# Moving the Down scaling off VectorE, and reordering slots, head and tail, in a fused state-space scan and gated FFN

### What is the reference?

```python
A = -jnp.exp(A_log)                                  # 512 channels x 16 states
xp = jnp.einsum('bld,rd->blr', x, x_proj_w)          # dt_in (16), B (16), C (16)
dt = jax.nn.softplus(jnp.einsum('blr,dr->bld', dt_in, dt_proj_w) + dt_proj_b)
dA = jnp.exp(dt[..., None] * A)
dBx = dt[..., None] * B[:, :, None, :] * x[..., None]
def step(h, inp):
    dA_t, dBx_t, C_t = inp
    h = dA_t * h + dBx_t
    return (h, jnp.einsum('bdn,bn->bd', h, C_t))
y = scan(step) + D * x
x = layernorm(x + y)
g = einsum(x, gate_wq * gate_scale[:, None]); u = einsum(x, up_wq * up_scale[:, None])
out = layernorm(x + einsum(silu(g) * u, down_wq * down_scale[:, None]))
```

### What was edited?

The product of Down for units 0 to 6 is no longer scaled out of PSUM by VectorE (`scaled`). ScalarE copies it to `yb` (`copy_down`), GpSimd multiplies it there by the scale (`scale_down`), and then adds the residual as before. On GpSimd `dBx` of slot 1's turn now stands ahead of the `pow` (`rstd_1`), and `h_last` is kept for two states at a time. VectorE's product `pair_h` stands directly behind the scan, ahead of the two adds. The tables of tiles, gates, casts, products, Down, softplus and the second LayerNorm are new. In the head, TensorE has 5 warm-up matmuls in place of 8, D and x_tok are loaded once x_chan has arrived, the B rows go out ahead of the Down scale and the first weights, D + 1 is made on GpSimd, the zero of E is written one step earlier and `row_peak` stands behind the first scan. In the tail, the last chunk of Down is made in two halves of 256 columns in two PSUM banks, and VectorE finishes each half by itself (`last_halves`); one `keep_warm` is gone.

```diff
@@ -26,10 +26,7 @@
 AXX = mybir.AxisListType.X
 
 
-TILES_AT = {2: (("U", 2), ("U", 3), ("U", 6)), 3: (("U", 7), ("G", 0), ("G", 1)), 4: (("G", 2), ("G", 3), ("G", 4)),
-            5: (("G", 5), ("G", 6), ("G", 7)), 6: (("G", 8), ("G", 9), ("G", 10)), 7: (("G", 11), ("G", 12), ("G", 13)),
-            8: (("U", 10), ("U", 11), ("U", 0)), 9: (("U", 1), ("U", 4), ("U", 5)), 10: (("U", 8), ("U", 9), ("U", 12)),
-            11: (("U", 13),)}
+TILES_AT = {2: (('U', 2), ('U', 3), ('U', 6)), 3: (('U', 7), ('G', 0), ('G', 1)), 4: (('G', 2), ('G', 3), ('G', 4), ('G', 5)), 5: (('G', 6), ('G', 7)), 6: (('G', 8), ('G', 9), ('G', 10), ('G', 11)), 7: (('G', 12), ('G', 13)), 8: (('U', 10), ('U', 11), ('U', 0), ('U', 1)), 9: (('U', 4), ('U', 5), ('U', 8), ('U', 9)), 11: (('U', 12),), 12: (('U', 13),)}
 
 LAST_TILES_AT = {3 + p: (("G", 2 * p), ("G", 2 * p + 1)) for p in range(PAIRS)}
 for p in range(PAIRS):
@@ -38,7 +35,7 @@
 
 BY_POOL = (1, 3, 5)
 
-DOWN_AT = {12: (0, 7), 13: (7, 18), 14: (18, 29), 15: (29, 40), 16: (40, 56)}
+DOWN_AT = {12: (0, 5), 13: (5, 24), 14: (24, 37), 15: (37, 40), 16: (40, 56)}
 
 XP_AT = {(0, 1): 1, (0, 10): 2}
 XP_AT.update({(q - 2, 0): q for q in range(3, NU)})
@@ -47,19 +44,22 @@
 DT_AT.update({(q - 2, 2): q for q in range(3, NU)})
 SOFTPLUS_AT = {(0, 4): 1}
 SOFTPLUS_AT[0, 13] = 2
-SOFTPLUS_AT.update({(q - 2, 13): q for q in range(3, NU)})
+SOFTPLUS_AT.update({(q - 2, 15): q for q in range(3, NU)})
 
 CONVERT_AT = (0, 1, 2, 6, 7, 8, 9, 10, 11, 14, 15, 16, 16)
 
-PLUS_AT = {2: 0, 3: 1}
+DOWN_COPY_AT = {14: 0, 16: 1}
+DOWN_SCALE_AT = {16: 0, 17: 1}
+
+PLUS_AT = {1: 0, 3: 1}
 LN2_AT = {6: 0, 7: 1}
-RSTD2_AT = {7: 0, 8: 1}
-NORM2_AT = {8: 0, 9: 1}
+RSTD2_AT = {8: 0, 9: 1}
+NORM2_AT = {12: 0, 13: 1}
 
 IDLE_AT = tuple((r, s) for r in (NU - 2, NU - 1) for s in (0, 2))
 
 UP_ORDER = (1, 3, 5, 0, 2, 4, 6)
-ORDER = (1, 3, 0, 2, 5, 4, 6)
+ORDER = (3, 1, 0, 2, 5, 4, 6)
 
 
 def order_of(q):
...
@@ -195,8 +196,8 @@
             "ln1_st", "ln1_mv", "ln1_nm", "ln1_rstd", "ln1_nmr", "x2_set", "x2T_ps", "xh_set", "xl_set")
         gate_ps, up_ps, g_set, silu_set, h_set, up_sb, hq_set, hh_set, hl2_set = sems(
             "gate_ps", "up_ps", "g_set", "silu_set", "h_set", "up_sb", "hq_set", "hh_set", "hl2_set")
-        down_ps, ds_done, y_set, ln2_st, ln2_mv, ln2_nm, ln2_rstd, ln2_nmr, out_set = sems(
-            "down_ps", "ds_done", "y_set", "ln2_st", "ln2_mv", "ln2_nm", "ln2_rstd", "ln2_nmr", "out_set")
+        down_ps, ds_done, y_mul, y_set, ln2_st, ln2_mv, ln2_nm, ln2_rstd, ln2_nmr, out_set = sems(
+            "down_ps", "ds_done", "y_mul", "y_set", "ln2_st", "ln2_mv", "ln2_nm", "ln2_rstd", "ln2_nmr", "out_set")
         stage_in = [sem(f"stage_in{i}") for i in range(NST)]
 
         block = ctx.enter_context(nc.Block())
@@ -317,11 +318,12 @@
             sp.dma_start(ident[:], identity).then_inc(id_in, 16)
             sp.dma_start(gs_sb[:], gs).then_inc(scale_in, 16)
             sp.dma_start(us_sb[:], us).then_inc(scale_in, 16)
+            sp.wait_ge(xc_in[0], 16)
             sp.dma_start(D1[:], Dw.to_broadcast([P, D])).then_inc(D_in, 16)
             load_tok(0)
+            rows_out(0)
             sp.dma_start(ds_bc[:], dscale.to_broadcast([P, D])).then_inc(dsc_in, 16)
             load_weights(0)
-            rows_out(0)
             for m in range(1, 4):
                 b_pair(m)
             load_weights(1)
@@ -330,7 +332,7 @@
             load_tok(1)
             load_weights(3)
             for r, scans, ffn, ends, setup in rounds():
-                for s in range(NS if r <= NU else 13):
+                for s in range(NS):
                     if scans and s % 2 == 0 and r * 8 + s // 2 + 4 < 8 * NU:
                         b_pair(r * 8 + s // 2 + 4)
                     for i, at in enumerate(CONVERT_AT):
@@ -435,8 +437,20 @@
                     if stop:
                         last.then_inc(down_ps, 1)
 
+            def down_last():
+
+                q = NU - 1
+                ps = fill("down", q, 1)
+                for half, to in ((0, ps[:, 0:D // 2]), (1, E[:, 0, 0, :])):
+                    d0 = half * D // 2
+                    for part in (0, 1):
+                        for t in range(OT):
+                            last = nc.tensor.matmul(to, hp[:, part, t, P:2 * P], wd16[:, t, d0:d0 + D // 2],
+                                                    start=(part == 0 and t == 0), stop=(part == 1 and t == OT - 1))
+                    last.then_inc(down_ps, 1)
+
             pe.wait_ge(warm_set, 1)
-            for i in range(8):
+            for i in range(5):
                 nc.tensor.matmul(F[1][:, 0:TU], warm[:, 0:P], warm[:], start=True, stop=True)
             pe.wait_ge(xw_in, 16)
             project_x(0, H[0])
@@ -466,9 +480,9 @@
                     if 0 <= j < NS * NU:
                         h_to_tok(j, 0)
                         h_to_tok(j, 1)
-                    if ends and s + NS in DOWN_AT:
+                    if ends and r <= NU and s + NS in DOWN_AT:
                         down(r - 2, *DOWN_AT[s + NS])
-                    if r == NU and s in (0, 2):
+                    if r == NU and s == 2:
                         keep_warm()
                     if ffn and s == 1:
                         x2_to_chan(r - 1, 0)
@@ -488,8 +502,11 @@
                     if ffn:
                         for kind, t in tiles_at(r, s):
                             tile(kind, r - 1, t)
-                    if ffn and s in DOWN_AT:
+                    if ffn and s in DOWN_AT and r < NU:
                         down(r - 1, *DOWN_AT[s])
+                    if r == NU and s == NS - 1:
+                        down(r - 1, 0, 2 * OT)
+                        down_last()
 
         @block.scalar
         def _(act):
@@ -575,6 +592,11 @@
                 act.wait_ge(*product_done(q, p))
                 nc.scalar.copy(hp[:, 0, 2 * p:2 * p + 2, :], hf[:, p]).then_inc(hh_set, 1)
 
+            def copy_down(q, c):
+                act.wait_ge(down_ps, 2 * q + c + 1)
+                wait(act, out_done[2 * (q % 2) + c], 16 * (q // 2))
+                nc.scalar.copy(yb[:, q % 2, c, :], F[bank("down", q, c)][:]).then_inc(ds_done, 1)
+
             def norm2(q, c):
                 act.wait_ge(ln2_nmr, 2 * q + c + 1)
                 nc.scalar.activation(yb[:, q % 2, c, :], yb[:, q % 2, c, :], ACT.Identity, bias=nmr2[:, c:c + 1],
@@ -585,10 +607,10 @@
                     act.wait_ge(stage_in[i % NST], 16 * (i // NST + 1))
                     nc.scalar.copy(CH[i][1], place(i, CH[i][1])).then_inc(w_conv, 1)
 
-            GATES_AT = {4: (0, 1), 5: (2,), 6: (3,), 7: (5,), 8: (6,)}
+            GATES_AT = {4: (0,), 5: (1, 2), 6: (3,), 7: (5, 6)}
             GATES_FIRST_AT = {7: 4}
             UPS_AT = {3: 1, 4: 3, 9: 5}
-            CAST_AT = {8: (1,), 9: (3, 0), 10: (2,), 12: (5, 4), 13: (6,)}
+            CAST_AT = {8: (3,), 9: (1, 0), 11: (2, 5), 12: (4, 6)}
             SILUS_AT = {6: 0, 10: 1}
 
             act.dma_start(xw[:], xproj.rearrange("(k p) r -> p k r", p=P)).then_inc(xw_in, 16)
@@ -646,6 +668,10 @@
                         gates(r - 1, s - 3, ACT.Silu)
                     if scans and ffn and s in SILUS_AT:
                         silus(r - 1, SILUS_AT[s])
+                    if ffn and scans and s in DOWN_COPY_AT:
+                        copy_down(r - 1, DOWN_COPY_AT[s])
+                    if ends and r <= NU and s + NS in DOWN_COPY_AT:
+                        copy_down(r - 2, DOWN_COPY_AT[s + NS])
                     if ends and s in NORM2_AT:
                         norm2(r - 2, NORM2_AT[s])
                     if ffn and scans and s in CAST_AT:
@@ -670,7 +696,8 @@
                 pool.wait_ge(scan_done, j + 1)
                 q, n = j // NS, j % NS
                 wait(pool, carry_set, q)
-                nc.gpsimd.tensor_scalar(h_last[:, :, n], h[:, j % 4, :, TU - 1], 1.0, None, ALU.mult).then_inc(hl_set, 1)
+                nc.gpsimd.tensor_scalar(h_last[:, :, n - 1:n + 1], h[:, j % 4 - 1:j % 4 + 1, :, TU - 1].rearrange("p l k -> p k l"),
+                                        1.0, None, ALU.mult).then_inc(hl_set, 2)
 
             def first_product(q):
                 pool.wait_ge(dt_set, 2 * q + 2)
@@ -724,8 +751,13 @@
                 pool.wait_ge(ln2_rstd, n)
                 nc.gpsimd.tensor_tensor(nmr2[:, c:c + 1], nm2[:, c:c + 1], rstd2[:, c:c + 1], ALU.mult).then_inc(ln2_nmr, 1)
 
+            def scale_down(q, c):
+                pool.wait_ge(ds_done, 2 * q + c + 1)
+                pool.wait_ge(scales_set, 1)
+                nc.gpsimd.tensor_tensor(yb[:, q % 2, c, :], yb[:, q % 2, c, :], ds_bc[:], ALU.mult).then_inc(y_mul, 1)
+
             def plus_x2(q, c):
-                pool.wait_ge(ds_done, 2 * q + c + 1)
+                pool.wait_ge(y_mul, 2 * q + c + 1)
                 nc.gpsimd.tensor_tensor(yb[:, q % 2, c, :], yb[:, q % 2, c, :], acc[:, q % 3, c, :], ALU.add).then_inc(y_set, 1)
 
             def product(q, p):
```

(68 more changed lines are left out.)

### What did one profiled run look like?

The page is one execution under the profiler, slowest core; times in us unless marked ns, Lnnn a source line. Parts: engine busy times, 40 slices in busy tenths (PEclk is TensorE's granted clock), DMA queues, the critical chain, the costliest instruction groups (busy, mean ns, idle before and its releaser), DMA issues.

```text
span 596.9 us, 10613 instructions
## 1 busy us (share of the span) xinstructions
PE 510.9 (86%) x3535; PEld 381.1 (64%) x3535; DVE 538.4 (90%) x620; ACT 453.6 (76%) x896; POOL 482.6 (81%) x430
## 2 busy tenths in 40 slices
PE   6656689879997999979997999979998889879995
PEld 4444458754786559754786559745786469755872
DVE  3999988799999999999999999999999999998233
ACT  4898967986789948995889948995699648981341
POOL 2898759697999979997999979997999977992140
PEclk9665668999999899999999999999999999989998
DMA  6978212101221112111221012110112101000000
GB/s 207 377 265 314 90 38 88 28 27 36 72 72 54 35 37 77 67 55 36 72 72 63 27 37 72 41 62 22 37 37 72 31 23 37 37 0 1 1 37 36
DMA packets 22921, 41.71 MB, mean 70 GB/s; under 512 B 3265, under 2 KB 7617, under 8 KB 22866
## 3 DMA queue, kind: packets, MB, share of 16 engines
q1 hardware_dynamic: 21776, 40.85, 20.5%
q10 hardware_dynamic: 1090, 0.17, 0.2%
HBM read 36.68 MB, written 4.33 MB: 69 GB/s over the span
## 4 chain that ended last, share of the span: by engine, by line
PE 35%; ACT 33%; issue 14%; DVE 12%; POOL 3%; DMA 2%; SPq 0%; DVEq 0%; ACTq 0%; POOLq 0%
ACT psE L500 14%; PE psF L380 13%; PE psH L368 9%; PE psF L433 5%; DVE acc L820 5%; ACT L500 4%; ACT sg L554 3%; DVE h L806 3%; PE psF L388 2%; ACT sg L561 2%; ACT L561 2%; ACT hp L576 2%; DVE stage L863 2%; PE psF L404 2%; ACT L528 2%
## 5 line engine op out<-in xcount | busy, mean ns | idle before, releaser
L693 POOL TENSOR_TENSOR dBx<-u_chan,Bb 128x1024 f32<-128x1024 f32 x126 | 297.6, 2363 | 8.0 <-DVE h L806 4.1
L806 DVE TENSOR_TENSOR_SCAN h<-psE,dBx 128x1024 f32<-128x1024 f32 x128 | 292.0, 2282 | 9.1 <-issue 5.2
L500 ACT ACTIVATE psE<-dt_chan,A 128x255 f32<-128x255 f32 x512 | 212.1, 466 | 15.5 <-DVE h L806 15.1
L368 PE MATMUL psH<-ident,h 128*128 128x128 f32 x1024 | 155.7, 293 | 41.2 <-DVE acc L820 34.6
L820 DVE SCALAR_TENSOR_TENSOR acc<-psH,C_tok,acc 128x512 f32<-128x512 f32 x240 | 166.8, 735 | 3.5 <-PE psH L368 3.3
L368 PEld LDWEIGHTS psH<-ident,h 128*128 128x128 f32 x1024 | 122.9, 150 | 73.4 <-DVE h L806 45.5
L380 PE MATMUL psF<-xh,wu 128*128 128x256 f16 x448 | 106.0, 281 | 23.7 <-DVE stage L863 15.6
L380 PE MATMUL psF<-xl,wu 128*128 128x256 f16 x448 | 105.7, 280 | 0.0
L433 PE MATMUL psF<-wd,hp 128*128 128x512 f16 x448 | 103.2, 379 | 0.5
L380 PE MATMUL psF<-xh,wg 128*128 128x256 f16 x448 | 100.5, 273 | 2.8 <-ACT sg L554 2.1
L380 PE MATMUL psF<-xl,wg 128*128 128x256 f16 x448 | 100.4, 273 | 0.0
(11 more groups left out here) (106 smaller groups left out, 461.5 us busy)
## 6 DMA issues: line engine op xcount, KB each, us to landing
Bb<-B_rows SPq DMA_DIRECT2D x63, 256.0 KB, 3.2
x_chan<-in_x_chan SPq DMA_DIRECT2D x8, 512.0 KB, 3.9
x_tok<-in_x SPq DMA_DIRECT2D x8, 512.0 KB, 5.3
out_y<-yb SPq DMA_DIRECT2D x16, 256.0 KB, 2.0
stage<-in_wg SPq DMA_DIRECT2D x2, 896.0 KB, 10.0
stage<-in_wu SPq DMA_DIRECT2D x2, 896.0 KB, 9.1
hp<-in_wg SPq DMA_DIRECT2D x2, 896.0 KB, 9.3
hp<-in_wu SPq DMA_DIRECT2D x2, 896.0 KB, 8.5
```

Source lines behind the costliest of these rows:

```text
L368: last = nc.tensor.transpose(H[c][:, k * P:(k + 1) * P], h[:, j % 4, k, c * P:(c + 1) * P], ident[:])
L500: nc.scalar.activation(E[:, j % 2, k, 1:TU], dt_chan[:, q % 3, k, 1:TU], ACT.Exp, scale=A[:, k, n:n + 1]).then_inc(dA_ready, 1)
L693: nc.gpsimd.tensor_tensor(dBx[:, j % 4], u_chan[:, q % 2], Bb[:, j // 2 % 4, j % 2:j % 2 + 1, :].to_broadcast([P, KC, TU]), ALU.mult).then ...
L806: nc.vector.tensor_tensor_scan(h[:, j % 4].rearrange("p k t -> p (k t)"), E[:, j % 2].rearrange("p k t -> p (k t)"), dBx[:, j % 4].rearran ...
```

### How fast was the old version?

| | before |
|---|---|
| median time | 597.19 us |
| the profiled execution's own time | 598.66 us |
| its span | 596.9 us |
| granted TensorE clock, mean | 0.934 |
| VectorE busy | 538.4 us, 90% |
| TensorE busy (matmuls) | 510.9 us, 86% |
| GpSimd busy | 482.6 us, 81% |
| ScalarE busy | 453.6 us, 76% |
| VectorE busy from 281 to 349 us, about one round | 66.99 of 68 us |
| TensorE, GpSimd, ScalarE busy in the same stretch | 61.57, 62.39, 55.35 us |
| 16 multiplications of Down by its scale on VectorE (line 869) | 10.7 us, 670 ns each |
| 126 `dBx` products on GpSimd (line 693) | 297.6 us, 2363 ns each |
| 16 additions of the residual on GpSimd (line 729) | 1.26 to 1.28 us each where shown at 288.41 and 292.97 us |

### What was expected?

VectorE was taken to bound the rounds (busy 66.99 of 68 us). Gains of 4.1 + 1.2 + 2 + 1 = 8.3 us, less a little for new waits, gave 589.3 us, range 585.0 to 593.8.

### Faster or slower?

New time over old: 0.9941, so faster.

The changed kernel takes 590.70 us (median of 17 runs, 589.48 to 597.26); the kernel before, run 17 times beside it, takes 594.31 us (593.03 to 598.36). The ratio is 0.9941, with a 95% interval of 0.9919 to 0.9963: faster by 0.6%, or 3.6 us. The three runs ahead of the prediction (median 597.19 us) had come out high.

A forecast was written before the change was run, and what follows sets the result against it.

The forecast's parts named there:

- 0.58 us at each boundary, nothing from the scalings in slot 0 where ScalarE's decays come late, and both in the two last rounds: Slots 15 and 0: 14 Down scalings of 0.58 us leave VectorE, gaining 4.1 us and 1.2 us.
- a dBx fits in GpSimd's 4.04 us of idle time before the pow: GpSimd before the pow: one dBx (2.36 us) and the first multiplication fit, and GpSimd stays ahead of the scans.
- the new head gives 2 us: Head: five warm-ups start the projection up to 2 us earlier, ScalarE's 1.02 us wait mostly goes; together 2 us.
- The step on the tail, 1 us: Tail: the three 0.69 us passes after the last matmul, done on halves, save about 1 us.
- The rival, four tiles in a slot holding up the adds: Four-tile slots: adds wait 0.6 us for TensorE in seven rounds, 17 us lost, about 606 us; chance of slower 0.04.

The follow-up runs named there:

- run 17: Not a label but a count: the unchanged kernel before was run 17 times beside the changed kernel; median 594.31 us.

### Why was the prediction right in sign and place, and wrong in size?

The prediction gave 589.3 us, and 590.70 us was measured. That they lie so close is partly luck: it took 7.9 us off 597.19 us, and more runs put the kernel before at 594.31 us. The measured gain is 3.6 us, less than half of the forecast one. In what follows a slot is the step from one scan on VectorE to the next, a round the 16 slots of one unit, and a boundary the step from the last scan of a round to the first of the next.

**The main cause of the gain: 14 scalings of Down left VectorE, which sets the length of the rounds.** With this move alone the kernel took 590.95 us beside 593.69 us for the kernel before (ratio 0.9966, interval 0.9936 to 0.9996), and the first boundary with a scaling in it fell from 7.43 to 6.83 us. The whole change takes 4.4 us less in rounds 2 to 7 (386.72 against 391.14 us from scan to scan). No run had the new tables without the move, so what they would bring by themselves isn't shown.

**The step "0.58 us at each boundary, nothing from the scalings in slot 0 where ScalarE's decays come late, and both in the two last rounds" was right.** With the whole change and the pow put ahead of the dBx again, the five boundaries inside rounds 2 to 7 take 6.83 us in place of 7.43 (3.0 us), slots 0 and 1 together stay at 8.11 us in rounds 2 to 5, and they shorten by 0.6 us each in rounds 6 and 7 (1.2 us). In these rounds that is the sum the step gave. The rest of that kernel's 5.4 us comes from slots 11 and 12, which take 8.56 us together in place of 8.74, six times: the prediction had no term for it.

**The step "a dBx fits in GpSimd's 4.04 us of idle time before the pow" was wrong in what it left out.** By GpSimd's own time it fits: the idle time fell to 0.18 us and no scan waited. But VectorE's instruction for `ve`, a TENSOR_SCALAR on 128 x 2 numbers just ahead of the round's first scan, doesn't end before the dBx that is running on GpSimd. It took 0.78, 0.76 and 1.12 us ahead of rounds 3, 5 and 7 in place of 0.17 us, and the boundary steps there were 7.42, 7.39 and 7.75 us, so three gains of 0.6 us were lost again; in rounds 3 and 5, 0.43 us of it came back in slot 1, where VectorE then waited less for ScalarE's decays. These are the rounds in which GpSimd also adds a carry to each dBx (0.21 us each) and is later. Two runs show the cause from both sides: with the pow first `ve` took 0.17 us everywhere and rounds 2 to 7 became 0.94 us shorter (the kernel took 588.93 us beside 593.69); with `h_last` kept after every state, which makes GpSimd later still, `ve` took 1.67, 1.62 and 2.14 us, these rounds took 390.05 us and the kernel 594.01 us, as much as the kernel before (593.52 us beside it). The order of pow and dBx isn't all of it: in a kernel with the pow first, `ve` took 0.84 us at one boundary, from 473.85 to 474.69 us, beside GpSimd's multiplication of Down by its scale, which ran to 474.67 us. In all 15 cases in the traces where `ve` took over 0.3 us, it ended 0.02 to 0.04 us after such a dBx or multiplication on GpSimd. The Trainium skill, "SBUF — State Buffer", section "Who interferes with whom", says that VectorE and GpSimd share one pair of ports, that a `tensor_scalar` can take it, and that whoever comes second is blocked until the other's instruction ends. The trace agrees: the dBx started first, at 471.70 us, and ended at 474.05 us; `ve` started at 472.96 us and ended at 474.08 us.

**The step "the new head gives 2 us" was wrong.** Softplus of the first unit was ready 1.56 us earlier, but the first scan started only 0.57 us earlier (15.72 us against 16.29; a second trace of the kernel before had it at 15.46), and the second scan 1.2 us later (22.14 against 20.93 us). Over all traces the start of the first product for `u_chan` lies at 9.77 to 10.73 us with the new head (four traces) and at 10.49 to 12.03 us with the old one (seven), but the first scan at 15.71 to 16.49 us against 15.46 to 16.73 us. The second product for `u_chan` took 2.64 us beside GpSimd's `x_tok`; alone it takes 0.69 us. The same section of the Trainium skill says that a VectorE instruction with two inputs in SBUF contends with a GpSimd instruction that reads SBUF. These 2.64 us agree; the first product doesn't, which kept its 0.69 us in a run in which GpSimd's D + 1, a TENSOR_SCALAR, ran for another 0.5 us beside it (times on GpSimd are rough in the profile). With the old head in the changed kernel 591.24 us were measured, so head new or old makes no difference that could be measured. Round 0 as a whole took 65.04 us against 61.77 and 61.34 us. About 1.8 us of the loss lie between the first two scans: 1.0 us is the maximum of the scales (`row_peak`), which now stands there, and 0.8 us the instructions for `ds_bc` and `us_sb`, which wait for GpSimd's dBx (0.49 and 2.33 us, before 1.82 and 0.22). GpSimd makes those dBx later than before, at 17.02 to 18.28 us in the four traces with the new head and 14.92 to 16.12 us in the others, with a wait for the B rows in front of them, though the program sends these out earlier; that wasn't forecast, and why is open. Another 2.0 us lie in slots 4 and 5, where TensorE's dt projection took 3.78 us in place of 1.99, with the granted clock at 0.50, its lower level, from 30 to 35 us (before 0.83 and 0.65). The runs vary in this: with the pow first, the same projection took 1.99 us at a granted clock of 0.95 and those two slots 3.50 us each; with the last low part of h late it was 3.78 us at 0.50 again. Whether the change makes the low clock there more frequent stays open.

**The step on the tail, 1 us, was about right:** 0.7 us (56.6 to 55.9 us). The three passes after the last matmul alone shortened by 0.8 us (3 x 0.69 to 3 x 0.43).

**The rival, four tiles in a slot holding up the adds, didn't happen.** VectorE waited 0.8 us in all for the transposes between 145 and 475 us. The new tables rather help: with the Down move alone in the old tables, TensorE waited for the last low part of h, the add at a boundary waited up to 1.74 us, and only 1.2 us were gained in rounds 2 to 7 (389.91 us). Which of the new pieces helps was only in part found. Moving Down's matmuls as well took 390.50 us; with the last pair of h one slot earlier too, the boundaries fell to 6.84 us but the decays of slot 15 came late behind softplus (391.54 us); with softplus in slot 15 too it was 389.99 us (ratio 0.9952), no less than with the move alone. The remaining 3.3 us to the whole change lie in the pieces not tried one by one in the old kernel (tiles and gates, products ahead of the adds, pairs of h_last). Of the steps, slots 11 and 12 make 2.4 us of it, slot 14 1.3 and slots 0 and 1 0.9, while the boundaries are 1.4 us longer in the whole change; which piece does what stays open. Undone alone in the changed kernel, the pairs of h_last cost 3.3 us in these rounds (390.05 us), and putting the last low part back cost 0.3 (387.02 us), as much as single steps vary.

### What carries over to other kernels?

When one engine sets the time, work taken off it counts at once only where no other engine's result is due just behind; look for the waits that stand ahead of its next instruction, and expect part of the moved work to come back as a wait for another engine. Before filling another engine's idle time, look at what the bounding engine runs in the same microseconds: a 0.17 us instruction on VectorE took up to 2.14 us here, nearly as long as the 2.36 us instruction on GpSimd beside it. Such a wait shows in no idle time, since the held instruction counts as busy: compare the durations of equal instructions. The kernel before already had one, 1.82 us for `ds_bc`. Compare the stretches between the fixed beats of a kernel (here the scans) rather than whole spans, and get a second trace of the kernel before: its median had been 2.9 us too high with three runs.

### What did the runs show of the hardware?

- TENSOR_SCALAR instructions on VectorE lasted until a running GpSimd TENSOR_TENSOR ended: 128 x 2 elements in 0.71 to 2.14 us in place of 0.17, 128 x 14 in 2.31 to 2.33 in place of 0.22, 128 x 512 in 1.82 in the kernel before and 2.67 in another run, against 0.49 in the changed kernel. In these runs the cost went with what was left of the GpSimd instruction and not with the size of the held one. The scans and the adds beside the same dBx kept 2.28 us and about 0.73 us in all runs.
- A TENSOR_TENSOR on VectorE (`u_chan`, 128 x 512) took 2.64 us beside a TENSOR_TENSOR on GpSimd and 0.69 us alone.
- A delay of GpSimd by keeping `h_last` singly lengthened `ve` at three boundaries by 0.89, 0.86 and 1.02 us (0.78 to 1.67, 0.76 to 1.62, 1.12 to 2.14).
- TensorE's granted clock from 75 to 105 us was between 0.71 and 0.97 in different runs, and round 1 took from 69.8 to 71.1 us at 0.71 and 0.73, 67.8 us at 0.87 in the kernel before, and 64.3 to 65.6 us at 0.85 to 0.97 in kernels with the Down move.
